# GNN + mixture-of-experts layer: results loaded up to five turns ahead, seven experts' weights resident, aggregated columns read in place

## The diff under test

The double result buffer of `final_norm` becomes one of five, and SyncE requests results up to five turns ahead, before the stores instead of between them. The memory for it comes from the experts' weights and biases, now freed before the final norm. The ring of experts' weights grows from 4 to 7, so `node_update` requests seven experts' weights (1 MB each) ahead of the biases and tail rows, and the experts stage requests the remaining nine. In `node_update` TensorE takes its stationary operand straight from `s.agg`; ScalarE's copies and their semaphore are gone.

```diff
--- before.py
+++ after.py
@@ -49,7 +49,7 @@
 NG = ET // WT_TILES
 XB = 128
 HW = D + 2
-WR = 4
+WR = 7
 N_TURNS = (2 * N + NX * (XB - 1)) // XB + 1
 XL = -(-(N + XB) // P) * P
 AWAY = NX * XL
@@ -167,17 +167,20 @@
         s.turns = sb("turns", [1, NX], I32)
         s.before = sb("before", [1, NX], I32)
         s.total = sb("total", [1, 1], I32)
-        s.w1_sb = sb("w1_sb", [P, WR, DC, FF], F32)
-        s.w2_sb = sb("w2_sb", [P, WR, FC, D], F32)
-        s.b1_sb = sb("b1_sb", [P, NX, FC], F32)
-        s.b2_sb = sb("b2_sb", [P, NX, D], F32)
-        s.beta_sb = sb("beta_sb", [P, D], F32)
+        expert_ctx = ctx.enter_context(ExitStack())
+        xb = lambda name, shape, dt: expert_ctx.enter_context(nc.sbuf_tensor(name, shape, dt))
+        s.b1_sb = xb("b1_sb", [P, NX, FC], F32)
+        s.b2_sb = xb("b2_sb", [P, NX, D], F32)
+        s.beta_sb = xb("beta_sb", [P, D], F32)
+        s.w1_sb = xb("w1_sb", [P, WR, DC, FF], F32)
+        s.w2_sb = xb("w2_sb", [P, WR, FC, D], F32)
         s.w_in = [nc.alloc_semaphore(f"w_in{r}") for r in range(WR)]
         s.b_in = nc.alloc_semaphore("b_in")
         s.semaphores.append(s.b_in)
         s.semaphores += s.w_in
         node_update(s)
         experts(s)
+        expert_ctx.close()
         final_norm(s)
         nc.clear_and_free_semaphores(s.semaphores)
 
@@ -1167,7 +1170,6 @@
         TURNS = NT // G
         xt = sb("u_xt", [P, G, D], F32)
         xn = sb("u_xn", [P, G, D], F32)
-        aggs = sb("u_aggs", [P, 2, DC, P], F32)
         xnT = sb("u_xnT", [P, 2, DC, P], F32)
         hT = sb("u_hT", [P, 2, DC, P], F32)
         stats = sb("u_stats", [P, G, DC, 6], F32)
@@ -1214,8 +1216,8 @@
         tails_out = [sem(f"u_tails_out{half}") for half in range(2)]
         ramps, tail_set, none_out, counts_set, ranks_ready, both_ready, placed, slots_ready, scattered, counted = map(
             sem, ["u_ramps", "u_tail_set", "u_none_out", "u_counts_set", "u_ranks_ready", "u_both", "u_placed", "u_slots", "u_scattered", "u_counted"])
-        eps_set, gate_in, x1_ready, xnT_done, xnT_copied, aggs_ready, x_done, mv_ready, std_ready, h_ready = map(
-            sem, ["u_eps_set", "u_gate_in", "u_x1_ready", "u_xnT_done", "u_xnT_copied", "u_aggs_ready", "u_x_done", "u_mv_ready", "u_std_ready", "u_h_ready"])
+        eps_set, gate_in, x1_ready, xnT_done, xnT_copied, x_done, mv_ready, std_ready, h_ready = map(
+            sem, ["u_eps_set", "u_gate_in", "u_x1_ready", "u_xnT_done", "u_xnT_copied", "u_x_done", "u_mv_ready", "u_std_ready", "u_h_ready"])
         hT_done, hT_copied, logit_done, logit_read, link_sem, top_ready = map(
             sem, ["u_hT_done", "u_hT_copied", "u_logit_done", "u_logit_read", "u_link", "u_top"])
         x_t, xn_t = tiled(s.x), tiled(s.xn)
@@ -1384,7 +1386,6 @@
                 for k in tiles:
                     if k >= 2:
                         act.wait_ge(x_done, k - 1)
-                    act.activation(aggs[:, k % 2, :, :], s.agg[:, :, k * P:(k + 1) * P], ACT.Identity).then_inc(aggs_ready, 1)
                     act.wait_ge(xnT_done, k + 1)
                     act.activation(xnT[:, k % 2, :, :], pT[k % 2][:, :, :], ACT.Identity).then_inc(xnT_copied, 1)
 
@@ -1425,9 +1426,8 @@
             def sum_x(k):
                 if k >= 2:
                     pe.wait_ge(x1_ready, k - 1)
-                pe.wait_ge(aggs_ready, k + 1)
                 for c in range(DC):
-                    pe.matmul(pX[k % 2][:, :], aggs[:, k % 2, c, :], s.WT[:, c, :], start=(c == 0), stop=False)
+                    pe.matmul(pX[k % 2][:, :], s.agg[:, c, k * P:(k + 1) * P], s.WT[:, c, :], start=(c == 0), stop=False)
                 pe.wait_ge(xnT_copied, k + 1)
                 for c in range(DC):
                     last = pe.matmul(pX[k % 2][:, c * P:(c + 1) * P], xnT[:, k % 2, c, :], s.KV[:, c, :], start=False, stop=(c == DC - 1))
@@ -1646,8 +1646,8 @@
     ctx, sb, ps, sem = scope(s)
     with ctx:
         TURNS = NT // G
-        DB = 8
-        res = sb("f_res", [P, 2, 2, G, D], F32)
+        DB, RB = 8, 5
+        res = sb("f_res", [P, RB, 2, G, D], F32)
         by = sb("f_by", [P, DB, 2, P], F32)
         z = sb("f_z", [P, G, D], F32)
         scale = sb("f_gamma", [P, D], F32)
@@ -1661,27 +1661,26 @@
         pY = [[ps(f"f_pY{b}{m}", [P, 2, D]) for m in range(HALF)] for b in range(2)]
         y_of = lambda k: pY[k // G % 2][k % G // 2][:, k % G % 2, :]
         in_bank = lambda q: min(q | 1, G - 1) + 1
-        res_in = [[sem(f"f_res_in{b}{j}") for j in range(2)] for b in range(2)]
+        res_in = [[sem(f"f_res_in{i}{j}") for j in range(2)] for i in range(RB)]
         gamma_in, eps_set, by_ready, y_done, mv_ready, std_ready, scaled, o_ready, out_out, link_sem = map(
             sem, ["f_gamma_in", "f_eps_set", "f_by_s", "f_y", "f_mv_s", "f_std_s", "f_scaled", "f_o_ready", "f_out", "f_link"])
         turn_of = lambda a, i: a[i * G * P:(i + 1) * G * P, :].rearrange("(q p) d -> p q d", p=P)
         block = ctx.enter_context(nc.Block())
 
         def fetch(engine, i, j):
-            engine.dma_start(res[:, i % 2, j, :, :], turn_of(s.results[j * NP:(j + 1) * NP, :], i)).then_inc(res_in[i % 2][j], 16)
+            engine.dma_start(res[:, i % RB, j, :, :], turn_of(s.results[j * NP:(j + 1) * NP, :], i)).then_inc(res_in[i % RB][j], 16)
 
         @block.sync
         def _(sp):
             fetch(sp, 0, 0)
-            fetch(sp, 1, 0)
-            fetch(sp, 1, 1)
+            for i in range(1, TURNS):
+                if i >= RB:
+                    sp.wait_ge(y_done, (i - RB + 1) * G)
+                for j in range(2):
+                    fetch(sp, i, j)
             for i in range(TURNS):
                 sp.wait_ge(o_ready, (i + 1) * G)
                 sp.dma_start(turn_of(s.out, i), s.h_keep[:, i * G:(i + 1) * G, 0:D]).then_inc(out_out, 16)
-                if i + 2 < TURNS:
-                    sp.wait_ge(y_done, (i + 1) * G)
-                    for j in range(2):
-                        fetch(sp, i + 2, j)
             sp.wait_ge(out_out, 16 * TURNS)
 
         @block.scalar
@@ -1712,8 +1711,8 @@
                 pe.matmul(y_of(k), s.ident[:, :], s.h_keep[:, k, 0:D], start=True, stop=False)
                 for j in range(2):
                     pe.wait_ge(by_ready, 2 * k + j + 1)
-                    pe.wait_ge(res_in[i % 2][j], 16 * (i // 2) + 16)
-                    last = pe.matmul(y_of(k), by[:, k % DB, j, :], res[:, i % 2, j, q, :], start=False, stop=(j == 1))
+                    pe.wait_ge(res_in[i % RB][j], 16 * (i // RB) + 16)
+                    last = pe.matmul(y_of(k), by[:, k % DB, j, :], res[:, i % RB, j, q, :], start=False, stop=(j == 1))
                 last.then_inc(y_done, 1)
 
         @block.vector
```

## What the kernel has to compute

```python
xn = _layernorm(x, axis=-1)
x = x + _L0_gnn_ref(xn, edge_attr_64, W, A, src, dst) + _L0_mix_ref(xn[None], ...)[0]
x = x + _L0_ffn_ref(_layernorm(x, axis=-1)[None], ...)[0]

# _L0_gnn_ref: attention over the edges, summed by destination
z = h @ W.T
...
h_out = segment_sum(alpha[:, None] * z[src], dst, N)
# _L0_ffn_ref: two of sixteen experts for each node
gate_logits = x @ gate_w + gate_b
topk_vals, topk_idx = top_k(gate_logits, 2)
topk_w = softmax(topk_vals)
h = relu(einsum('bsh,ehf->bsef', x, w1) + b1)
expert_out = einsum('bsef,efh->bseh', h, w2) + b2
moe = sum(topk_w * expert_out[topk_idx])
y = x + moe
return (y - mean(y)) / sqrt(var(y) + EPS) * gamma + beta
```

## Where the time went without the edit

| | before |
|---|---|
| median of 3 runs (lowest, highest) | 2360.09 us (2358.91, 2365.99) |
| profiled execution: its own time / span | 2362.9 / 2361.1 us |
| mean granted TensorE clock | 0.786 |
| busy over the span | PE 1702.0, DVE 1096.4, ACT 691.0, POOL 1181.8 us |
| 1600 to 1650 us (node update): PE busy, DMA share, GB/s | 41.46 us of 50, 0.82, 232 |
| 1650 to 1700 us (end of node update) | 14.45 us of 50, 0.61, 175 |
| 1900 to 2000 us (experts): PE busy, granted clock | 96.52 us of 100, 0.99 |
| 2200 to 2250 us (final norm): PE busy, clock, DMA share, GB/s | 19.20 us of 50, 0.70, 0.36, 110 |
| 2300 to 2361 us (final norm) | 22.74 us of 61, 0.67, 0.33, 105 |

### Its profile

How to read it: one execution, slowest core, us unless ns; L and a number is a source line. 1 busy time by engine, 2 the same in 40 slices (tenths; PEclk the granted TensorE clock), 3 DMA queues, 4 the chain that set the end, 5 groups by cost and what they waited for, 6 DMA issues and landing times. The chain is left out here.

```text
span 2361.1 us, 43454 instructions
## 1 busy us (share of the span) xinstructions
PE 1702.0 (72%) x12645; PEld 1474.2 (62%) x12645; DVE 1096.4 (46%) x3353; ACT 691.0 (29%) x1303; POOL 1181.8 (50%) x1247
## 2 busy tenths in 40 slices
PE   5956666028787877788788877678299989896543
PEld 5956565026666666666666665577199988785432
DVE  7969999853333333333333333466222222222334
ACT  1319998001111111111111111233044434333210
POOL 2426777037777777777777777146522222221000
PEclk9998998556767677766766667788599999998766
DMA  7947665013333333333333333348422222522233
GB/s 260 330 145 241 225 230 168 1 50 111 111 111 112 112 111 111 111 110 111 112 112 111 111 111 111 112 138 232 133 81 71 82 79 85 161 81 94 87 110 97
DMA packets 187190, 299.38 MB, mean 127 GB/s; under 512 B 40480, under 2 KB 119580, under 8 KB 186977
## 3 DMA queue, kind: packets, MB, share of 16 engines
q1 hardware_dynamic: 121324, 147.72, 20.1%
q0 software_dynamic: 47552, 129.93, 18.4%
q10 hardware_dynamic: 18260, 21.16, 2.7%
HBM read 255.36 MB, written 44.14 MB: 127 GB/s over the span
## 5 line engine op out<-in xcount | busy, mean ns | idle before, releaser
L1022 POOL DMA_INDIRECT g_rows<-xn_rows,srcT x784 | 743.1, 948 | 328.0 <-issue 316.4
L1130 PE MATMUL g_pA<-g_place,g_rows 128*128 128x128 f32 x3136 | 738.9, 390 | 210.0 <-DMA g_rows<-xn_rows,srcT 127.3
L1130 PEld LDWEIGHTS g_pA<-g_place,g_rows 128*128 128x128 f32 x3136 | 589.8, 270 | 358.5 <-issue 252.1
L1083 DVE TENSOR_TENSOR agg<-agg,g_pA 128x256 f32 x196 | 82.5, 421 | 580.9 <-PE g_pA L1130 580.5
L1569 POOL DMA_INDIRECT results<-x_res,x_place x108 | 104.9, 971 | 354.2 <-DVE x_res L1632 354.2
L1554 ACT ACTIVATE x_hid<-x_pH,b_sb 128x128 f32<-128x128 f32 x432 | 158.0, 367 | 253.4 <-PE x_pH L1593 228.8
L1599 PE MATMUL x_pY<-w_sb,x_hid 128*128 128x256 f32 x864 | 215.2, 393 | 15.9 <-DVE x_res L1632 15.9
L1010 ACT ACTIVATE g_sq<-g_dev 128x256 f32<-128x256 f32 x49 | 20.4, 416 | 694.3 <-DVE g_dev L1041 694.3
L1593 PEld LDWEIGHTS x_pH<-x_xT,w_sb 128*128 128x128 f32 x1728 | 213.6, 196 | 14.7 <-issue 8.7
L1593 PE MATMUL x_pH<-x_xT,w_sb 128*128 128x128 f32 x1728 | 216.3, 280 | 3.9 <-issue 2.5
L1077 DVE TENSOR_SCALAR g_place<-g_ramp,relT,alphaT 128x128 f32<-128x128 f32 x784 | 206.6, 361 | 24.8 <-issue 23.9
(11 more groups left out here) (284 smaller groups left out, 1984.0 us busy)
## 6 DMA issues: line engine op xcount, KB each, us to landing
t_low<-low_digits SPq DMA_DIRECT2D x98, 512.0 KB, 4.5
a_attr<-in_edge_attr SPq DMA_DIRECT2D x49, 512.0 KB, 5.4
x_rows<-rows_by_expert SPq DMA_DIRECT2D x109, 129.0 KB
g_rows<-xn_rows,srcT POOLq DMA_INDIRECT x784, 2.8
w_sb<-in_w ACTq DMA_DIRECT2D x24, 512.0 KB, 5.0
f_res<-results SPq DMA_DIRECT2D x13, 896.0 KB, 9.3
xt<-in_x SPq DMA_DIRECT2D x49, 128.0 KB, 3.5
xn_rows<-xn ACTq DMA_DIRECT2D x7, 896.0 KB
```

Source lines behind the costliest of these rows:

```text
L1022: pool.indirect_dma_start(rows[:, t % GU, :], None, s.xn, bass.IndirectOffsetOnAxis(ap=s.srcT[:, t:t + 1], axis=0)).then_inc(row_in[t % GU ...
L1130: last = pe.matmul(pA[n][:, c, :], rows[:, q, c * P:(c + 1) * P], place[:, q, :], start=(m == 0 and c == 0), stop=(m == WT_TILES - 1 and c ...
```

## Measured

The kernel now needs 3.6% less time.

The changed kernel takes 2277.07 us (2276.05 to 2279.91, 4 runs), the kernel before 2362.29 us (4 runs in all): a ratio of 0.9641, 95% interval 0.9621 to 0.966. The profiled execution took 2279.91 us with a span of 2278.0 us and a mean granted clock of 0.794.

The account below looks back on a forecast made before the run. The prediction took the final norm's TensorE to be paced by transfers of results. From 2360 us it took 69 for the final norm and 3 for the copies, added 1 for queued weights: 2289 us, range 2273 to 2303.

Parts of the forecast that it names:

- The main cause: Final norm: TensorE sat idle 73.9 us for results requested only after an earlier turn's store; 69 us saved, net.
- The 5 us kept back: Final norm: about 5 us of waiting would remain, from queued transfers at the start and VectorE's hand-over showing more often.
- A higher granted clock "could add a few": Final norm: a higher granted clock in the denser stretch could save a few us more, not counted in the sum.
- the experts stage "stays": Experts stage: no change expected, since TensorE was busy 96.5 us of 100 with the smaller ring.
- The copies: Node update: removed copies lie beside TensorE, which waited only 2.3 us for them; 3 us saved.
- The 3.1 MB more ahead of the biases and tail rows: SyncE's queue before the experts stage: 13 us of added weight transfers, mostly hidden; 1 us lost, up to 10 in range.
- The strongest rival: Final norm: SyncE's queue serves one transfer per 9.2 us, 184 us; kernel ends near 2372 us; chance of slower 0.02.

## Review

### Why the prediction was right, and where its sum was not

The kernel was forecast at 2289 us, 71 us faster, and took 2277.07 us, 85 us faster than the 2362.29 us beside it: inside the range, the cause right and one term missed.

**The main cause was as predicted.** In the final norm TensorE waited for results, because they were asked for too late. That wait fell from 73.9 to 6.8 us, and the final norm from 185.0 to 113.7 us of the profile. With the old buffers and order of requests alone put back, the kernel took 2356.56 us in its one run and the wait was 73.8 us again; 79 us of the gain hang on this part. The ring of weights, below, is worth the other 6 of the 85 us.

**The cause behind the cause is the order of requests, not the number of buffers.** The prediction named the request behind an earlier turn's store. With only two buffers and each request moved ahead of the store, the kernel took 2275.33 us, as fast as with five. In the kernel before, the double buffer overlapped next to nothing: the store stands behind the next turn's statistics, so the request went out when TensorE had already finished all that was loaded. The landing, a median of 9.2 us, then stood bare in each turn from the third on, and TensorE waited up to 12.2 us at a time.

**The 5 us kept back were near in size, but for another reason.** The prediction took the whole 73.9 us of waiting out of the 159 us between TensorE's first and last product on results, which left 85, and added 5 for a crowded start and for VectorE's hand-over. What stayed were 6.8 us of waiting for the first two results, and they are not new: the kernel before waited 6.7 us there, 6.2 of them ahead of the first product and so outside the 159 us. With two buffers it is 6.8 us as well, so the start was no worse for being crowded. VectorE's hand-over stayed at 11.4 us in every profile. It had been paid in full before, ahead of the wait for results and not hidden by it. So the waiting fell by 67.1 us, and the stretch became 87.8 us.

**A higher granted clock "could add a few", and it did.** The final norm's mean granted clock was 0.69 before and 0.80 after, and TensorE's busy time in it, for the same products, fell from 81.58 to 77.51 us. These 4.1 us and the 67.1 us of waiting make up the 71.3 us of the profile but for 0.1. With two buffers and early requests it was 0.83 and 72.68 us: that profile's final norm took 108.9 us, this one's 113.7, with the same waits. So about 5 us of the final norm vary from profile to profile with how often the clock is at its 1.2 GHz level, and the 71 us of the profile is the low end of 71 to 77 us.

**The failed step is that the experts stage "stays".** It gave 10.9 us in the profiles and 6 us in the runs (with the ring alone back at four experts' weights the kernel took 2283.18 us). The prediction read TensorE at 96.5 us of 100 busy in one stretch, 1900 to 2000 us, and concluded that a larger ring of weights could give nothing there. One stretch does not stand for a stage: from 2000 to 2100 us TensorE was busy 86.59 us with a DMA share of 0.41, for the stage's small experts bunch their weight loads there. TensorE never waited for the weights themselves; but their loads delay something that is waited for. A result scatter started 0.3 us behind a weight load's request was seen landed after 5.7 to 7.5 us instead of 2.4, its one buffer stayed taken, and TensorE stood still for about 3 us, in the kernel before once for 4.24 us. Call this a meeting. The ring of four makes twelve such loads inside the stage, the ring of seven nine. Three loads added at the ring of four's last three places, into a tile nobody reads, cost 5.6 us by the medians (range of its runs 2277.16 to 2285.05 us), and one of them showed the wait plainly. Nine loads added right behind the real ones cost 6 us in all: the scatters beside the real loads landed no later for them, but three other scatters did, and ScalarE lost time in waiting for that tile to be free. This speaks for a price by meetings rather than by megabytes, and the traces show meetings at work; the times alone do not shut out a price by megabytes. With the ring of four put back, the last of its three further loads made a wait of 3.0 us, the one before it 1.2 us, and the first none over 0.6 us.

The Trainium skill bears on this: "DMA: Bandwidth & Descriptors", section "Queues, rings and completion order", says that each DMA engine takes turns between the queues that have work, a packet at a time. By that rule a scatter shares the engines with the load at the head of ScalarE's queue, and what stands further back in that same queue adds nothing to its delay. The traces agree: with 1 MB more behind each load, the scatters beside them were still seen landed after 5.8 to 6.1 us. They do not show the packets' order itself.

**The copies were priced at 3 us and gave nothing.** With ScalarE's copies put back the kernel took 2276.96 us. They lay beside TensorE, as predicted; the 2.3 us of waiting they ended is not seen in the time. The row counts what ended the wait last: without copies TensorE waits 1.3 us for ScalarE's other copy and 0.5 us for VectorE instead.

**The 3.1 MB more ahead of the biases and tail rows cost nothing seen.** The tail rows were requested from 1677.8 us on, 1678.1 before, and the first rows at 1707.1 us, 1708.2 before. The last weights had been asked for at 1645.6 us, 32 us ahead of the tail rows, and no transfer of weights took more than 12.2 us to land.

**The strongest rival** was that SyncE's queue would serve its transfers one at a time at 9.2 us each. Thirteen at 9.2 us would have taken 120 us, longer than the whole stage of 113.7 us, and TensorE waited 6.8 us for them. Transfers of one queue overlap: 9.2 us was a latency and not a rate.

### What to carry to other kernels

Before adding buffers, look at what a load's request stands behind in its queue: a store that waits for the end of the chain makes a double buffer a single one, and moving one line can be worth as much as the memory. A load that nobody waits for still has a price where it meets a small transfer that somebody does wait for; have such loads done in a stage that has no such transfer (three of the twelve, done earlier, gave 6 us here), or give the small transfer a second buffer (this second cure was not tried). And read a stage in all its stretches: the worst one is where a change elsewhere may give something.

### What the runs showed of the hardware

- A scatter of 128 rows of 1 KB is seen landed after a median of 2.4 us in the experts stage, and after 5.7 to 7.5 us when it starts 0.3 us behind the request of a 1 MB load on another queue. Those that started 0.3 us ahead of such a request took 4.5 to 5.7 us. Another 1 MB behind that load in its queue changed nothing for the scatter beside it.
- After 4.24 us without work in the experts stage TensorE came back at a granted clock of 0.50, the 1.2 GHz level, for 2078 to 2083 us: eight products took 3.78 us, 1.99 us before the gap. The length of a gap does not say by itself whether the clock falls. After 3.07 and 3.04 us without work in the same trace eight products took 1.99 us. After only 2.65 us in the changed kernel's they took 3.52 us, with a granted clock of 0.50 for 2032 to 2035 us.
- With the same waits (6.8 and 11.4 us) the final norm took 113.7 us in the changed kernel and 108.9 us with two buffers and early requests. The granted clock was 0.80 against 0.83, and TensorE's busy time 77.5 against 72.7 us, which is the whole difference.
